# Reordered VectorE and ScalarE work, and a last product split by columns, in an eight-step graph convolution

## What was changed

Four places. In the opening VectorE halves batch 0's diagonal before it makes the first leaky maxima of `x`, and three of those four maxima go later, between searches for neighbours; the last search goes ahead of the first split. In each step of the loop ScalarE takes the slope of batch 1's second tile ahead of `p_hi` of its first, and VectorE makes both `p_up` tiles of batch 1 ahead of both `p_neg_lo`. The last mix of the last step is done in 384 and then 128 columns, the 128 into another bank with a sum by VectorE against a saved copy. `zeros` is a quarter as wide and broadcast.

```diff
-        zeros = sb("zeros", [P, N], BF16)
+        zeros = sb("zeros", [P, P], BF16)
...
+        parts_of_last = (slice(0, 3 * P), slice(3 * P, N))
+        old_points = sb("old_points", [P, P], F32)
+        last_ps = [points[1][1][:, parts_of_last[0]], mid_ps[1][:, parts_of_last[1]]]
...
-            for b in range(B):
-                for t in range(CT):
-                    sp.wait_ge(out_copied[b], t + 1)
-                    sp.dma_start(out[b, rows(t), :], x_sb[b][:, t, :]).then_inc(out_stored, 16)
-            sp.wait_ge(out_stored, 16 * B * CT)
+            for b, t in ((0, 0), (0, 1), (1, 0)):
+                sp.wait_ge(out_copied[b], t + 1)
+                sp.dma_start(out[b, rows(t), :], x_sb[b][:, t, :]).then_inc(out_stored, 16)
+            for k, columns in enumerate(parts_of_last):
+                sp.wait_ge(last_copied[k], 1)
+                sp.dma_start(out[1, rows(1), columns], x_sb[1][:, 1, columns]).then_inc(out_stored, 16)
+            sp.wait_ge(out_stored, 16 * (B * CT + 1))
...
                 slope(1, 0, s)
+                slope(1, 1, s)
                 p_hi_tile(1, 0, s)
-                slope(1, 1, s)
                 scale_main(0, 0, s)
                 p_hi_tile(1, 1, s)
...
+            make_near(1, 2)
             first_split_hi(1, 0)
-            make_near(1, 2)
             make_near(1, 3)
...
-            for b in range(B):
-                for t in range(CT):
-                    act.wait_ge(mixed[b], (STEPS - 1) * CT + t + 1)
-                    nc.scalar.copy(x_sb[b][:, t, :], points[b][t][:, :]).then_inc(out_copied[b], 1)
+            nc.scalar.copy(old_points[:, :], points[1][1][:, parts_of_last[1]]).then_inc(old_copied, 1)
+            for b, t in ((0, 0), (0, 1), (1, 0)):
+                act.wait_ge(mixed[b], (STEPS - 1) * CT + t + 1)
+                nc.scalar.copy(x_sb[b][:, t, :], points[b][t][:, :]).then_inc(out_copied[b], 1)
+            act.wait_ge(last_mixed[0], 1)
+            nc.scalar.copy(x_sb[1][:, 1, parts_of_last[0]], last_ps[0]).then_inc(last_copied[0], 1)
...
             nc.vector.memset(zeros[:, :], 0.0).then_inc(zeros_ready, 1)
-            first_p(0)
             half_norms(0)
-            first_p(1)
+            first_p(0, 0)
             diag_keys(0)
             right_keys(0, 0)
             nearest(0, 0)
             right_keys(0, 1)
             right_keys(0, 2)
             nearest(0, 1)
+            first_p(0, 1)
             nearest(0, 2)
+            first_p(1, 0)
+            first_p(1, 1)
             half_norms(1)
             nearest(0, 3)
...
+            nearest(1, 3)
             first_split_lo(0, 0)
-            nearest(1, 3)
             first_split_lo(0, 1)
...
             with dve.Fori(1, STEPS) as s:
-                for b in range(B):
-                    for t in range(CT):
-                        p_up_tile(b, t, s)
-                        p_neg_lo_tile(b, t, s)
+                for t in range(CT):
+                    p_up_tile(0, t, s)
+                    p_neg_lo_tile(0, t, s)
+                for t in range(CT):
+                    p_up_tile(1, t, s)
+                for t in range(CT):
+                    p_neg_lo_tile(1, t, s)
                 projection(s)
+            dve.wait_ge(old_copied, 1)
+            dve.wait_ge(last_mixed[1], 1)
+            nc.vector.tensor_tensor(x_sb[1][:, 1, parts_of_last[1]], last_ps[1], old_points[:, :],
+                                    ALU.add).then_inc(last_copied[1], 1)
...
+            def last_mix(k):
+
+                for h in range(2):
+                    for part in (proj_hi[1], proj_lo[1]):
+                        for i in range(HALF):
+                            m = h * HALF + i
+                            mm = nc.tensor.matmul(last_ps[k], part[:, m, rows(1)], near[1][:, m, parts_of_last[k]],
+                                                  start=(k == 1 and m == 0 and part is proj_hi[1]),
+                                                  stop=(h == 1 and part is proj_lo[1] and i == HALF - 1),
+                                                  skip_group_check=True)
+                mm.then_inc(last_mixed[k], 1)
...
-                nc.tensor.matmul(warm[:, :], zeros[:, 0:P], zeros[:, :], start=True, stop=True)
+                nc.tensor.matmul(warm[:, :], zeros[:, :], zeros[:, None, :].to_broadcast([P, NT, P]), start=True, stop=True)
...
-            with pe.Fori(NUM_BLOCKS + 1, STEPS) as s:
+            with pe.Fori(NUM_BLOCKS + 1, STEPS - 1) as s:
                 step(s, 1)
+            step(STEPS - 1, 1, last=True)
```

More of the change, by code:

```diff
@@ L138, in graph_blocks_kernel @@
         out_copied = sems("out_copied", B)
+        old_copied = sem("old_copied")
+        last_mixed = sems("last_mixed", 2)
+        last_copied = sems("last_copied", 2)
         block = ctx.enter_context(nc.Block())
@@ L344, in right_keys, with first_p @@
                 key(b, r, slice((r + 1) * P, N), right_ps[b][r]).then_inc(keys_made[b], 1)
-            def first_p(b):
+            def first_p(b, t):
                 dve.wait_ge(x_loaded[b], 16)
-                for t in range(CT):
-                    nc.vector.scalar_tensor_tensor(
-                        out=p_up[b][:, t, :], in0=x_sb[b][:, t, :], scalar=SLOPE, in1=x_sb[b][:, t, :],
-                        op0=ALU.mult, op1=ALU.max).then_inc(p_ready[b], 1)
+                nc.vector.scalar_tensor_tensor(
+                    out=p_up[b][:, t, :], in0=x_sb[b][:, t, :], scalar=SLOPE, in1=x_sb[b][:, t, :],
+                    op0=ALU.mult, op1=ALU.max).then_inc(p_ready[b], 1)
             def nearest(b, r):
@@ L537, in mix, with step @@
                 mm.then_inc(mixed[b], 1)
-            def step(s, w):
+            def last_mix(k):
[8 more added lines that the diff above has]
+                mm.then_inc(last_mixed[k], 1)
+            def step(s, w, last=False):
                 for b in range(B):
                     project(b, s, w)
-                for b in range(B):
-                    for o in range(CT):
-                        mix(b, o, s)
+                for b, o in ((0, 0), (0, 1), (1, 0)):
+                    mix(b, o, s)
+                if last:
+                    pe.wait_ge(old_copied, 1)
+                    for k in range(2):
+                        last_mix(k)
+                else:
+                    mix(1, 1, s)
             pe.wait_ge(zeros_ready, 1)
             for warm in warm_ps:
-                nc.tensor.matmul(warm[:, :], zeros[:, 0:P], zeros[:, :], start=True, stop=True)
+                nc.tensor.matmul(warm[:, :], zeros[:, :], zeros[:, None, :].to_broadcast([P, NT, P]), start=True, stop=True)
             for t in range(DT):
```

## The computation

```
K, NUM_BLOCKS, SLOPE = 8, 4, 0.01
# xyz = ctx_4096 (2, 512, 512), points = x (2, 256, 512), weights = fside_BxSxS_0 (2, 256, 256)
sq = jnp.sum(xyz * xyz, axis=1)
d2 = sq[:, :, None] + sq[:, None, :] - 2.0 * jnp.einsum('bdn,bdm->bnm', xyz, xyz)
_, idx = jax.lax.top_k(-d2, K)
for i in range(NUM_BLOCKS):
    shortcut = points
    p = jnp.where(points >= 0, points, SLOPE * points)
    g = _group_point(p, idx_t)
    c = jnp.einsum('oi,bin->bon', w_center[i], p)
    gn = jnp.einsum('oi,bikn->bokn', w_neighbor[i], g)
    points = (c + gn.sum(axis=2)) / (K + 1.0) + shortcut
...
x = _L0_xattn_ref(ctx_4096, x, fside_BxSxS_0, fside_BxSxS_0)
x = _L1_xattn_ref(ctx_4096, x, fside_BxSxS_0, fside_BxSxS_0)
```

## The kernel as it stood

| What | Value |
|---|---|
| Time before, median of 3 runs | 136.7 us (135.7 to 137.1) |
| The profiled execution's own time | 137.1 us |
| Its span | 135.3 us |
| TensorE matmul busy | 129.9 us (96%) |
| VectorE busy | 94.0 us (69%) |
| ScalarE busy | 81.7 us (60%) |
| GpSimd busy | 45.6 us (34%) |
| TensorE on the chain that ended last | 90% |
| Output DMA, median from issue to landing | 2.0 us |

### Profiler output for the unedited kernel

The page is one execution under the profiler, slowest core; times in us unless marked ns, Lnnn a source line. Parts: engine busy times, 40 slices in busy tenths (PEclk is TensorE's granted clock), DMA queues, the critical chain, the costliest instruction groups (busy, mean ns, idle before and its releaser), DMA issues.

```text
span 135.3 us, 2156 instructions
## 1 busy us (share of the span) xinstructions
PE 129.9 (96%) x761; PEld 113.4 (84%) x761; DVE 94.0 (69%) x175; ACT 81.7 (60%) x147; POOL 45.6 (34%) x47
## 2 busy tenths in 40 slices
PE   6997999999999999999999999999999999999990
PEld 1965996888889988998898899889988998899880
DVE  0049979995476975797579767967795789559700
ACT  3005375597647775685668476846675676667531
POOL 2000729103165307520760157025603650374000
PEclk9999999999999999999999999999999999999999
DMA  4997042233000000000000000000000000000034
GB/s 140 279 388 278 2 82 54 45 71 64 0 0 5 0 0 0 0 0 0 0 0 0 0 0 0 5 0 0 0 0 0 0 0 0 0 0 0 26 131 155
DMA packets 7173, 5.83 MB, mean 43 GB/s; under 512 B 4608, under 2 KB 5120, under 8 KB 7168
## 3 DMA queue, kind: packets, MB, share of 16 engines
q1 hardware_dynamic: 7168, 5.77, 14.1%
HBM read 3.67 MB, written 1.05 MB: 35 GB/s over the span
## 4 chain that ended last, share of the span: by engine, by line
PE 90%; DMA 4%; SPq 1%; DVE 1%; issue 1%; ACT 0%
PE bank L534 38%; PE bank L498 10%; PE bank L509 10%; PE bank L493 10%; PE bank L454 7%; PE bank L522 5%; PE bank L478 5%; DMA x_sb<-in_x_dram 4%; PE bank L448 3%; SPq L156 1%; PE bank L471 1%; PE bank L463 1%; DVE on_diagonal L326 1%; DVE p_up L350 1%; ACT x_sb L318 0%
## 5 line engine op out<-in xcount | busy, mean ns | idle before, releaser
L180 POOL TENSOR_TENSOR p_mid<-p_hi,p_neg_lo 128x512 fp32r<-128x512 f32 x28 | 36.3, 1298 | 52.8 <-DVE p_neg_lo L381 52.8
L534 PE MATMUL bank<-near,proj_hi 128*128 128x512 f32 x112 | 34.6, 390 | 0.0
L534 PE MATMUL bank<-near,proj_lo 128*128 128x512 f32 x112 | 34.5, 389 | 0.0
L381 DVE SCALAR_TENSOR_TENSOR p_neg_lo<-p_hi,p_up 128x512 fp32r<-128x512 f32 x28 | 19.4, 693 | 19.6 <-ACT p_hi L252 19.6
L252 ACT ACTIVATE p_hi<-p_up 128x512 fp32r<-128x512 f32 x28 | 17.7, 632 | 20.8 <-DVE p_up L374 20.8
L534 PEld LDWEIGHTS bank<-near,proj_lo 128*128 128x128 f32 x112 | 21.0, 188 | 4.5
L534 PEld LDWEIGHTS bank<-near,proj_hi 128*128 128x128 f32 x112 | 20.6, 188 | 3.9
L498 PE MATMUL bank<-w_neg_lo,p_neg_lo 128*128 128x256 f32 x112 | 23.2, 289 | 0.0
L493 PE MATMUL bank<-w_hi,p_hi 128*128 128x256 f32 x112 | 22.5, 282 | 0.0
L261 ACT CAST proj_hi<-xyz_sb 128x512 fp32r<-128x512 f32 x28 | 17.0, 622 | 8.8 <-DVE xyz_sb L389 8.8
L374 DVE SCALAR_TENSOR_TENSOR p_up<-bank,p_slope 128x512 f32<-128x512 f32 x28 | 19.2, 684 | 0.3 <-ACT p_slope L248 0.3
(11 more groups left out here) (42 smaller groups left out, 100.4 us busy)
## 6 DMA issues: line engine op xcount, KB each, us to landing
xyz_sb<-in_ctx_dram SPq DMA_DIRECT2D x8, 256.0 KB, 5.9
x_sb<-in_x_dram SPq DMA_DIRECT2D x2, 512.0 KB, 6.5
out_dram<-x_sb SPq DMA_DIRECT2D x4, 256.0 KB, 2.0
w_sb<-in_fside_BxSxS_dram SPq DMA_DIRECT2D x2, 256.0 KB, 6.9
markedT<-marked SPq DMA_TRANSPOSE x8, 2.4
```

What stands on the lines that cost most here:

```text
L180: nc.gpsimd.tensor_tensor(p_mid[b][:, t, :], p_hi[b][:, t, :].bitcast(F32), p_neg_lo[b][:, t, :].bitcast(F32), ALU.add).then_inc(p_mid_rea ...
L381: nc.vector.scalar_tensor_tensor(out=p_neg_lo[b][:, t, :], in0=p_hi[b][:, t, :].bitcast(F32), scalar=UP, in1=p_up[b][:, t, :], op0=ALU.mul ...
L534: mm = nc.tensor.matmul(points[b][o][:, :], part[:, m, rows(o)], near[b][:, m, :], start=False, stop=(h == 1 and part is proj_lo[b] and i ...
```

## Expected

TensorE was taken to bound nearly everything. Gains of 0.15 us (opening), 0.65 (loop) and 0.5 (end), less 0.4 for narrow matmuls, summed to about 0.9 us: 135.8 us predicted, range 134.5 to 137.0.

## On the chip

New time over old: 1.0339, so slower.

The changed kernel takes 141.0 us (median; 140.71 to 141.58) against 136.5 us for the kernel before (median of four executions): ratio 1.0339, 95% interval 1.0275 to 1.0403. It is slower, by about 4.6 us. The profiled execution took 140.71 us with a span of 138.9 us, 3.6 us more than before.

The account below looks back on a forecast made before the run.

Parts of the forecast that it names:

- TensorE bounds the kernel: Whole kernel: TensorE is 96% busy and 90% of the chain that ended last, so only idle stretches and tail give time.
- Loop: Seven loop steps: batch 1's second p_neg_lo comes some 0.3 us earlier, gaining 0.1 us for six or seven steps, 0.65 us.
- The dependency part: Loop: TensorE could take the second p_neg_lo about 0.1 us earlier; the first tile, 0.7 us later, is still early enough.
- Opening: Before the loop: halving first gives up to 1.2 us; three maxima, 1.9 us against 0.85 spare, leave about 0.15 us.
- the little that was forecast for opening and tail together: Opening keeps about 0.15 us; the end gains 0.5 us, against 0.4 us for 16 matmuls in the mix.
- Tail: Last mix and end: smaller sum and store gain 0.5 us; 16 matmuls in place of 8 cost 0.4 us.
- The 0.11 us for a narrow matmul: Last mix: a 128-column matmul takes near 0.11 us, the middle between 0.057 us, in proportion, and 0.228 us.
- Smaller zeros change nothing: Start of the kernel: the smaller zeros change nothing, as the loads follow.
- The strongest way to the other side: Last mix and loop: 128-column matmuls cost as much as 512-column, 1.4 us; p_mid stalls TensorE 0.2 us a step; 138.2 us.

## Afterwards

### Why the prediction was wrong

The main cause of the slowdown is that the new order in the loop makes VectorE's `p_neg_lo` of batch 1's second tile (made from `p_hi` and `p_up`, both in SBUF) run while GpSimd's `p_mid` of the first one (the sum of `p_hi` and `p_neg_lo`) does, and the two engines do not run such work side by side: in each of seven steps that `p_neg_lo` takes 1.68 us in place of 0.69, and the step 13.64 us in place of 13.13. This is shown by taking the cause away in two ways: with the loop's order alone put back the ratio to the kernel before fell from 1.034 to 1.008, and with the new order kept but GpSimd's sum cut to one column it fell to 1.002 and the step to 13.03 us. With a 512-column GpSimd sum in that place, on tiles that VectorE doesn't touch, `p_neg_lo` took 1.68 us again. The other 0.8% came from the opening, where GpSimd's sums for `w_mid` and VectorE's maxima of batch 1's `x` met in the same way: with `w_mid` moved away too, the ratio was 0.998. The Trainium skill, "SBUF — State Buffer", section "Who interferes with whom", states that a VectorE (DVE) instruction with two SBUF inputs contends with a GpSimd instruction that reads SBUF, and that the order of issue decides which of them blocks. The trace agrees: GpSimd starts 0.16 us earlier and keeps its 1.29 us, and VectorE ends 0.55 us after GpSimd does.

Point by point:

- *TensorE bounds the kernel, and only its idle stretches and the tail can give time.* Right for what can be won. What can be lost is not bounded that way: 0.5 us of new waiting a step came from VectorE, which was busy 69% of the span.
- *Loop: the second p_neg_lo comes 0.3 us earlier, a gain of 0.1 us a step.* This step failed, and it decides the result: the step lost 0.51 us. It put nothing for GpSimd's `p_mid`, which the new order lays beside that `p_neg_lo`. The old duration of 0.69 us was measured while `p_neg_lo` and `p_mid` took turns, 1.99 us from one `p_neg_lo` to the next. At 0.92 us apart it was 1.68 us, and the tile came 0.51 us later in the step (4.04 us after its first projection, where it had been 3.53). The dependency part was sound: with GpSimd's sum cut to one column the tile comes 0.48 us earlier than before and the step gains 0.10 us.
- *Opening: 1.2 us won at batch 0's half norms, 1.9 us of maxima put in ahead of batch 1's, 0.15 us kept.* The first came: the wait of 1.08 us is gone. The maxima were mis-sized, as here too nothing was put for GpSimd: two of the three took 2.35 us beside GpSimd's `w_mid`, so the three cost 3.0 us and the wait moved to batch 1's norms, 1.75 us. With `w_mid` moved away (and the loop's order put back) the two took 1.28 us and the kernel stood at 0.998 of before (0.996 to 1.001), in line with the little that was forecast for opening and tail together, though the interval takes in no gain at all.
- *Tail: 0.5 us won by the smaller sum and store, 0.4 us lost to 128-column matmuls.* Both near: 0.60 won and 0.45 lost in the profiles. The 0.11 us for a narrow matmul was picked between two far bounds; that they start 0.10 us apart is in part luck.
- *Smaller zeros change nothing.* TensorE began its warm-up at 0.99 and not 1.19 us, and then waited for the first load all the same.
- *The strongest way to the other side, 138.2 us, by a stall at p_mid and costly narrow matmuls.* Neither came; the slowdown had another way in, and 141.0 us lies beyond it and beyond the range.

What was not tried: ScalarE's and VectorE's new order each alone, the new loop order with `p_mid` on another engine, and a `p_neg_lo` with one of its inputs in PSUM.

### What to carry to other kernels

A duration read from a trace belongs to the company it was measured in. Before reordering VectorE work, look at which of its operations read two tensors from SBUF and lay them beside GpSimd's rows: where they would newly overlap, count them one after the other. An even rhythm in an old trace (here 1.99 us, 0.69 and 1.30) may be what keeps two engines apart; and a delay put in to part them is only good if the next such operation isn't met instead (with `p_mid` held back until the second `p_neg_lo` was done, it met `proj_lo`, and the step grew to 14.3 us).

### What the runs showed of the hardware that was not expected

- Two-input VectorE work on SBUF and GpSimd sums run in turns, and either can be the one that waits. In the loop `p_mid` keeps its 1.29 us and `p_neg_lo` goes from 0.69 to 1.68; in the opening, where they take turns, each side is stretched: maxima 2.35 for 1.29 us, `w_mid` 3.41 for 2.50. There the first maximum starts 0.07 us ahead of GpSimd and keeps its 0.68 us, the second takes 1.76 us, and the two sums take 1.74 and 1.71 us, not 1.25.
- VectorE operations that read one tensor from SBUF and one from PSUM are not touched: two subtractions of a projection's products (`tensor_tensor`, 128x512) beside `p_mid` take 1.27 us, and the next two, with no GpSimd work beside them, 1.28. The section of the Trainium skill named above says the same of one SBUF input. `proj_lo`, a `tensor_tensor` of the same size but with both inputs in SBUF, took 2.37 us for two when a late `p_mid` ran beside it, and 1.29 otherwise.
- An fp32r matmul of 128 columns costs more than its share: the first six start 0.10 us apart (135.43 to 136.05), where 8 of 384 take 1.41 us (134.02 to 135.43), 0.18 us each, and one of 512 took 0.228 us.
